# Audio tower on eight cores: bias product of full height behind the tokens, a second attend in two free banks, values of pair 1 ahead of its scores, and new orders on ScalarE and VectorE

## The edit

- **Token bias.** `ones` and `tok_parts` get 128 rows (`tok_parts` is cleared first, the parts stand in its first 3 rows), and for each pair the product comes behind the tokens instead of ahead of them. The first filler has 7 products instead of 6, the second 7 instead of 5.
- **Router.** `router_mean`, `take_router`'s first copy and `centre_router` go. ScalarE centres the encoder weights instead, with two activations at its start (`centre_encoder`), and `fold_router`, now on `enc_c`, moves behind `turn_rows(0)`.
- **First norm.** VectorE makes statistics and centring of both pairs in a row, ahead of the router; `rows_turned(1)` moves from ScalarE to VectorE; `turn_rows(1)` moves behind `queries_keys(0)`.
- **Keys of pair 1.** The two own slots move from VectorE to ScalarE (`first_keys`), ahead of `queries(1)`.
- **Values of pair 1** stand ahead of its scores, on TensorE and on ScalarE. The two fillers of 3 around the token logits go; 2 come behind the scores.
- **Banks.** The eight banks are one tensor, `banks`, and `ps[p][n]` looks a bank up in a table. `attended(p, g)` gives each `attend` its two banks: those of `attend(0, 1)` are 3 and 4, of `attend(1, 1)` 2 and 3. The wait on `yT_sb` goes; `attend(0, 1)` waits for the copy of both pairs' values.
- **Middle and end.** Filler between the attends 1 instead of 2, none between the projections; both halves of `x2_turned(0)` on ScalarE; `attend(1, 0)` right behind the marks; group 1 of pair 0 gets its expert output first; gelus and `y_turned(1, g)` alternate; 4 fillers instead of 6 ahead of `turn_x2(1, 0)`.

The diff, cut to its core:

```diff
-        ps = [ctx.enter_context(nc.psum_tensor(f"ps{p}", [P, 4, 512], F32)) for p in range(NPAIR)]
+        banks = ctx.enter_context(nc.psum_tensor("banks", [P, 8, 512], F32))
+        ps = [[banks[:, n] for n in order] for order in ((2, 0, 1, 4), (7, 5, 6, 3))]
...
+        def attended(p, g):
+            return ((banks[:, 0:2], banks[:, 3:5]), (banks[:, 5:7], banks[:, 2:4]))[p][g]
...
+            def centre_encoder():
+                act.wait_ge(load["router"], 16)
+                act.activation(enc_scaled[:], enc_wt, ACT.Copy, scale=-1.0 / D, accum_out=enc_mean[:]).then_inc(enc_sb, 1)
+                act.wait_ge(enc_sb, 1)
+                act.activation(enc_c[:], enc_wt, ACT.Identity, bias=enc_mean[:]).then_inc(enc_sb, 1)
...
+            def first_keys(p):
+                act.wait_ge(k_sb, p + 1)
+                for n in range(OWN_SLOTS):
+                    mm = act.activation(k_bd[p][:, n, :], k[p][:], ACT.Copy, scale=slot[:, n:n + 1])
+                mm.then_inc(kbd_sb, 1)
...
             dve.memset(blank[:].bitcast(F32), 0.0).then_inc(blank_set, 1)
-            for p in PAIRS:
-                dve.memset(v[p][:], 0.0).then_inc(v_zero, 1)
+            dve.memset(tok_parts[:].bitcast(F32), 0.0).then_inc(tok_split, 1)
...
             def less_top(p):
-                for g in range(2):
-                    dve.wait_ge(sc_ps, p + 1)
+                dve.wait_ge(sc_ps, p + 1)
+                for g in range(2):
                     dve.tensor_reduce(top[p][:, units(g)], bank(p, g), AX_X, ALU.max).then_inc(sc_top, 1)
-                for g in range(2):
                     dve.wait_ge(sc_top, 2 * p + g + 1)
...
             def token_bias(p):
                 pe.wait_ge(ones_set, 1)
-                pe.wait_ge(tok_split, 4)
-                pe.matmul(stream(p)[:, :, 0:D], ones[:], tok_parts[:].unsqueeze(1).to_broadcast([PARTS, 2, D]), start=True, stop=False,
-                          skip_group_check=True)
+                pe.wait_ge(tok_split, 5)
+                pe.matmul(stream(p)[:, :, 0:D], ones[:], tok_parts[:].unsqueeze(1).to_broadcast([P, 2, D]), start=False, stop=True,
+                          skip_group_check=True).then_inc(tok_ps, 1)
...
             def attend(p, g):
                 pe.wait_ge(v_sb, p + 1)
+                if (p, g) == (0, 1):
+                    pe.wait_ge(v_sb, 2)
                 pe.wait_ge(sc_sb, 2 * p + 2)
-                if g == 1:
-                    pe.wait_ge(yT_sb, 2 * p + 1)
```

More of the change, by code:

```diff
@@ L47 @@
 V_B = SW_B + E
-MEAN = V_B + 2
-FIRST = MEAN + 1
+FIRST = V_B + 2
 ENC_B = 0
@@ L464, in keys @@
                 dve.wait_ge(k_sb, p + 1)
-                for n in range(SLOTS if p == 0 else OWN_SLOTS):
+                for n in range(SLOTS):
                     mm = dve.tensor_scalar(k_bd[p][:, n, :], k[p][:], slot[:, n:n + 1], None, ALU.mult)
@@ L492, in less_top, with sums @@
                                       ALU.subtract).then_inc(sc_sb, 1)
-            def sums(p):
-                for g in range(2):
-                    dve.wait_ge(pr_sb, 2 * p + g + 1)
-                    dve.tensor_reduce(den[p][:, units(g)], prob[p][:, units(g)], AX_X, ALU.add).then_inc(den_sb, 1)
+            def sums(p, g):
+                dve.wait_ge(pr_sb, 2 * p + g + 1)
+                dve.tensor_reduce(den[p][:, units(g)], prob[p][:, units(g)], AX_X, ALU.add).then_inc(den_sb, 1)
             def invert(p):
@@ L566, in _ @@
             split_token_bias()
-            row_stats(0, 0, tok_ps, bn1)
-            variances(0, 0, bn1, ag1, ve1)
-            row_stats(1, 0, tok_ps, bn1)
+            for p in PAIRS:
+                dve.memset(v[p][:], 0.0).then_inc(v_zero, 1)
+            for p in PAIRS:
+                row_stats(p, 0, tok_ps, bn1)
+                variances(p, 0, bn1, ag1, ve1)
             first_centre(0)
+            first_centre(1)
             take_router()
-            variances(1, 0, bn1, ag1, ve1)
-            centre_router()
-            first_centre(1)
+            rows_turned(1)
             keys(0)
             less_top(0)
-            keys(1)
-            sums(0)
+            for g in range(2):
+                sums(0, g)
             invert(0)
@@ L831, in _ @@
             pe.wait_ge(blank_set, 1)
-            keep_awake(ps[0][:, 2], 6)
-            for p in PAIRS:
-                token_bias(p)
+            keep_awake(ps[0][2], 7)
+            pe.wait_ge(ones_set, 1)
             for p in PAIRS:
                 tokens(p)
-            fold_router()
-            keep_awake(ps[0][:, 1], 5)
+                token_bias(p)
+            keep_awake(ps[0][1], 7)
             pe.wait_ge(ident_set, 1)
             turn_rows(0)
-            router_mean()
+            fold_router()
+            queries_keys(0)
             turn_rows(1)
-            queries_keys(0)
             queries_keys_rest(0)
@@ L885, in _ @@
             first_marks(1)
-            second_bias(1)
-            keep_awake(ps[0][:, 1], 2)
+            for g in range(2):
+                second_bias(1, g)
+            keep_awake(ps[0][1], 2)
             second_product(1, 0)
```

181 lines of the change are left out of this document (86 added, 95 removed).

## The computation

```python
h = patches(x) @ W.T + b                                  # width 192
h = h + attn(layernorm(h))                                # 12 heads of 16, causal, T = 31
h = h + ffn(layernorm(h))

def ffn(x):                                               # 8 experts, top 1
    x_enc = x @ enc_w + enc_b
    route_prob = softmax(x_enc @ sw_w + sw_b)
    onehot = one_hot(argmax(route_prob), 8)
    g = gelu(einsum('td,edr->ter', x, w1) + b1, approximate=False) * onehot[..., None]
    out = einsum('ter,erd->td', g, w2) + onehot @ b2
    return out * max(route_prob)[:, None]
```

## Where the time went without the edit

| | |
|---|---|
| median of 3 runs | 69.62 us (65.52 to 69.75) |
| profiled execution, its own time | 65.35 us |
| its span, slowest core (core 4) | 63.8 us |
| spans of cores 0 to 7 | 63.0, 59.6, 60.7, 63.6, 63.8, 59.9, 60.9, 62.9 us |
| TensorE matmuls busy | 54.7 us (86%), 545 instructions |
| VectorE / ScalarE / POOL busy | 31.1 / 19.5 / 18.9 us |
| matmuls on `blank` (L829) | 12.0 us, 37 records |

### Profiler output for the unedited kernel

How to read it: one execution, slowest core, us unless ns; L and a number is a source line. 1 busy time by engine, 2 the same in 40 slices (tenths; PEclk the granted TensorE clock), 3 DMA queues, 4 the chain that set the end, 5 groups by cost and what they waited for, 6 DMA issues and landing times.

```text
span 63.8 us, 1623 instructions; the slowest of 8 cores (59.6 to 63.8 us)
## 1 busy us (share of the span) xinstructions
PE 54.7 (86%) x545; PEld 37.1 (58%) x549; DVE 31.1 (49%) x101; ACT 19.5 (30%) x52; POOL 18.9 (30%) x32
## 2 busy tenths in 40 slices
PE   0989999949999989998987996599989995999930
PEld 0316883848559546674746742467759943766910
DVE  1960476041004409999980079689800566342040
ACT  0063000042109003933332841834923202028100
POOL 3658441200000000798800004099000040890000
PEclk9999999999999999999999999999999999999999
DMA  0498989600000000000000000000000000003021
GB/s 0 125 174 225 204 234 329 265 2 0 0 0 0 0 10 0 5 0 0 15 0 0 15 0 0 0 0 0 0 0 10 0 0 0 0 0 123 0 75 64
DMA packets 2275, 2.99 MB, mean 47 GB/s; under 512 B 383, under 2 KB 1754, under 8 KB 2266
## 3 DMA queue, kind: packets, MB, share of 16 engines
q1 hardware_dynamic: 1748, 2.41, 13.2%
q10 hardware_dynamic: 518, 0.46, 3.2%
HBM read 2.48 MB, written 0.39 MB: 45 GB/s over the span
## 4 chain that ended last, share of the span: by engine, by line
PE 78%; DVE 9%; issue 6%; POOL 1%; ACT 1%; DVEq 0%; POOLq 0%; ACTq 0%
PE ps L829 9%; PE ps L822 9%; PE ps L795 6%; PE ps L765 5%; PE ps L638 4%; PE ps L669 4%; PE ps L800 3%; PE ps L652 3%; PE ps L775 3%; PE ps L690 3%; PE ps L693 3%; PE ps L742 3%; PE ps L673 2%; PE ps L776 2%; PE ps L659 2%
## 5 line engine op out<-in xcount | busy, mean ns | idle before, releaser
L829 PE MATMUL ps<-blank 128*128 128x512 bf16 x37 | 12.0, 453 | 2.0 <-DVE blank L418 1.6
L279 POOL TENSOR_TENSOR l_exp<-euler,l_diff 128x16 f32<-128x16 f32 x2 | 6.2, 3082 | 4.9 <-DVE l_diff L537 4.9
L829 PEld LDWEIGHTS ps<-blank 128*128 128x128 bf16 x41 | 4.0, 109 | 6.2 <-issue 4.1
L258 POOL TENSOR_TENSOR rstd<-var_eps,half 128x2 f32<-128x2 f32 x4 | 2.8, 706 | 15.7 <-DVE var_eps L443 15.7
L436 DVE BATCH_NORM_STATS2 stats<-ps 128x6 f32<-128x192 f32 x8 | 2.5, 356 | 9.8 <-PE ps L776 7.1
L264 POOL TENSOR_SCALAR k_bd<-k,first 128x384 f32<-128x384 f32 x2 | 2.7, 1356 | 14.3 <-ACT k L328 14.3
L822 PE MATMUL ps<-w_s,gT 128*128 128x192 f32 x32 | 6.1, 334 | 0.0
L822 PEld LDWEIGHTS ps<-w_s,gT 128*128 128x128 f32 x32 | 5.1, 189 | 0.6 <-issue 0.3
L795 PE MATMUL ps<-x2T,w_s 128*128 128x256 f32 x16 | 3.9, 388 | 1.4 <-DVE x2T L524 1.4
L466 DVE TENSOR_SCALAR k_bd<-k,first 128x384 f32<-128x384 f32 x6 | 2.5, 470 | 5.4 <-ACT k L328 5.4
L322 ACT COPY xnT<-ps 128x256 f32<-128x256 f32 x4 | 1.3, 375 | 9.7 <-PE ps L652 9.7
(11 more groups left out here) (120 smaller groups left out, 96.1 us busy)
## 6 DMA issues: line engine op xcount, KB each, us to landing
w_s<-w SPq DMA_DIRECT2D x1, 512.0 KB, 7.6
w_s<-w SPq DMA_DIRECT2D x1, 384.0 KB, 7.9
qkv_s<-qkv_w SPq DMA_DIRECT2D x1, 288.0 KB, 4.8
qkv_s<-qkv_w ACTq DMA_DIRECT2D x1, 288.0 KB, 7.2
xT<-x_t SPq DMA_DIRECT2D x2, 128.0 KB, 2.8
proj_t<-proj_rows SPq DMA_DIRECT2D x1, 194.0 KB, 6.2
proj_s<-proj_w SPq DMA_DIRECT2D x1, 192.0 KB, 7.6
out<-o SPq DMA_DIRECT2D x1, 192.0 KB, 1.8
```

The source lines that it names most:

```text
L258: pool.tensor_tensor(rstd[p][:, k, :], var_eps[p][:, k, :], half[:], ALU.pow).then_inc(rs, 1)
L279: pool.tensor_tensor(l_exp[p][:], euler[:], l_diff[p][:], ALU.pow).then_inc(lexp_sb, 1)
L829: pe.matmul(b, blank[:, 0:P], blank[:], start=True, stop=True, skip_group_check=True)
```

## Timing with the edit

Change in run time: -8.0%.

The changed kernel takes 60.42 us (median of 4 runs, 59.94 to 60.59); the kernel before beside it took 67.62 (65.52 to 69.75), in two groups of runs, near 65.5 and near 69.7, of which the quicker one is compared: 0.9205 of the time before, 95% interval 0.9114 to 0.9295. The forecast was 60.1. The profiled execution took 60.59 us and its slowest core, core 0, spans 58.9; 1.69 us lie around it.

The account below looks back on a forecast made before the run. The prediction took TensorE in its written order, with its clock, as the bound. Span: 63.8 - 3.4 (clock) - 0.6 + 1.2 - 2.0 - 0.45 = 58.5, + 1.55 = 60.1 us; forecast's own range 58.2 to 61.5, high end 65.0.

Parts of the forecast that it names:

- Clock, 3.4 us less 1.2: Start, TensorE: earlier rise to the high clock gains 3.4 us in core 4; 1.2 us added back for core-to-core luck.
- the router term: Core 4, mean product to first transposition of pair 1: 1.66 us goes, less 0.44 filler and 0.6 wait; 0.6 us gained.
- three things: Start, TensorE: seventh filler; tokens not waiting for `tok_parts`, with 128-row bias; router products moved and `router_mean` gone; together 3.4 us.
- The 1.2 put back: Around `queries_keys(0)`: TensorE idle while waiting for `qkv_w` can lose the clock again; 1.2 us added for the slowest core.
- a clock that comes after 12 us: Sign against the forecast: it is wrong if any core's clock comes after 12 us.
- The new wait ahead of `turn_rows(0)`: Start: `first_centre(0)` stands behind `row_stats(1)` and `variances(1)`, so TensorE was charged up to 0.6 us of idle.
- Middle, 2.0: End of `values(0)` to end of attention of pair 0: 10.16 us becomes 8.04, taken as a 2.0 us gain.
- without a wait on yT: Middle: the second attend writes other banks, so attend(0,1) no longer waits for ScalarE's emptying, part of the 2.0 us.
- that rival: Ahead of `scores_of(1)`: ScalarE becomes the bound, its `k_bd` products at POOL's pace costing 1.6 us: 61.7 us, chance 0.11.
- Late part, 0.45: Expert stage of pair 0 and attention of pair 1: attend(1,0) starts 0.35 us later, yet 0.45 us is gained overall.

Follow-up runs that it names:

- the three fillers: Kernel before with three fillers of 512 columns added between the router's mean product and the second transposition of the tokens: 65.21 us, ratio 0.999.

## Looking back

### Why the prediction came out, and where it was wrong

**Clock, 3.4 us less 1.2.** The size came near: 3.3 in the slowest core against the net 2.8 with the router term. The reason came true in a small part. The prediction named three things, and by them the engine was to be at the high clock by the tokens, as core 2 was right behind its own. The step that failed is the gain given to the first two, the seventh filler and the tokens ahead of a bias of 128 rows: with them alone the slowest values start 0.94 sooner, without them the changed kernel is as quick, and in its cores 2 and 7 the tokens still take 3.11 us in all, against 1.70 in core 0. In their place the runs show the third, the router, with the first norm and the longer second filler: with these the queries and keys of pair 0 start at 10.9 to 12.3 us where they started at up to 15.6, and every core starts its values by 21.9. Which part of this block brings the clock stays open. The 1.2 put back for a clock that falls again was right in kind: cores 0 and 5 lost the clock from 12 to 15 us and are the slowest two, so that by one of the prediction's own signs, a clock that comes after 12 us, it was wrong.

**Router term, 0.6.** The new wait ahead of `turn_rows(0)` is 0.79 in core 0 and 1.12 in core 5, not up to 0.6. The term was costed as a side matter of 1.66 - 0.44 - 0.6; its block carried the clock as well.

**Middle, 2.0.** This term was mis-sized. From the end of the values of pair 0 to the statistics of x2 (36.84 before, 32.65 after) core 4 had 10.25, core 0 now has 9.3: 0.9 in place of 2.0; in core 1 the same way takes 8.65, a gain of 1.6. The difference of the two is, within 0.1, the 0.71 of "issue" inside the first projection, which no row of before had shown. The rest of the miss is small sizes: fillers behind the scores and between the attends 0.54 and 0.32 against 0.43 and 0.21, token logits 0.99 in the chain against 0.79, and the two projections with what is idle between them 1.85 without the hole against 1.75. attend(0,1) follows its predecessor after 1.02 without a wait on yT, as predicted.

**ScalarE.** The two `k_bd` products took 1.10 us against my 1.05; that rival fell. By the Trainium skill, "ScalarE: Activation LUTs", section "What ACT_TABLE_LOAD costs", my estimate was 1.1, and the trace agrees. The scores found q ready by 0.49 us; the run with the values behind them shows what this narrow fit is worth.

**Late part, 0.45.** From `turn_x2(0)` to `turn_x2(1)` 13.02 us became 12.40, 0.62. I had attend(1,0) 0.35 later; it starts 5.32 us after `turn_x2(0)`, before it was 5.57 (39.60 to 45.17). The filler and the second bias that stood ahead of it outweigh its wait, which is a tenth. From it to the end of the last projection the chain takes 4.05 (40.73 to 44.78) where I had worked out 3.65: the two products cost 0.52 in the chain each, not 0.34.

**The sum.** 58.5 against 58.9 of span, and 1.55 against 1.69 around it. The start gave 0.5 more than its net 2.8 and the late part 0.2 more than its 0.45, the middle 1.1 less than its 2.0. These misses cancelled in part, which is luck; and the largest term was right for a reason that was wrong in the main.

### What to carry to other kernels

Price a wait of TensorE by what it does to the clock too: the same 1.3 us cost 1.6 or more than 4, and the slowest of eight cores decides. Where cores of one program differ, look for the stretch in which real work is thin and late and take steps out of it, since filler put there moved the work by 1.35 us and the time not at all. When a term of a sum bundles several edits, undo them one by one before one of them gets the credit.

### What the runs showed of the hardware that I had not expected

- The granted clock reads 1.00 in core 4 before from 3 to 19 us, although L669 takes 1.92 us at 15.31 and 1.13 at 20.35. Here the stretch view of core 4 before; the fall in core 0 after shows as 0.50. So before a first rise the durations tell the speed and the granted column does not.

```profile
13.00:15.00 2.00, 1.09 (x6) 0.93 (x6) 0.97 (x3) 0.51 (x2) 0.00 (x0) 1.00 0.00 0
15.00:17.00 2.00, 2.00 (x7) 1.33 (x5) 0.00 (x0) 0.65 (x2) 0.00 (x0) 1.00 0.00 0
```

- TensorE holds for 0.71 us inside one projection, waiting for nothing that the profile shows, in core 0 after, for 0.57 to 1.15 in all cores with the keys on VectorE, and by only 0.1 to 0.2 in other cores after. The Trainium skill, "Runtime: NRT & Kernel Launch", section "Instruction fetch mechanics", says that engines refill their instructions by blocks over a DMA queue of their own, mostly hidden. The trace has such loads on an instruction queue in this stretch; that they cause the hole was not tried and stays open.
- The span goes on for 1.94 to 2.29 us behind VectorE's last result in the kernel before, but for 2.0 to 3.3 in the three kernels made from it with a changed start and its old end (core 0: 3.06, 3.34 and 3.06). None of the edits touches the store. Why is open, and such an offset of about 1 us can hide a gain made elsewhere, as it did with the three fillers.
